# Newton's step for the norms of Q and K on POOL, and another order on VectorE and ScalarE, in a stack of local attention layers

## The chip, the core and the metric

One NeuronCore of a Trainium2 chip runs the whole program in one launch. It has TensorE (matmuls into PSUM), VectorE, ScalarE and POOL (GpSimd) with an instruction stream each, and SP, which here issues nearly all DMAs. The engines meet through semaphores only. The metric is the device time of one execution in microseconds.

## The reference

Seven stages are applied to `x` (2 x 1024 rows of 128): window attention, a mixture of experts, causal attention, the mixture again, an attention with contextual positions, then a stack of six local attention layers with feed-forward layers, a linear attention, and the same stack a second time. The change lies in the two stacks. One layer of a stack, shortened:

```python
def l2norm(t):
    return t / jnp.maximum(jnp.linalg.norm(t, axis=-1, keepdims=True), 1e-12)
...
def attn_layer(x, Wqkv, qs, ksc, Wo):
    q, k, v = jnp.split(x @ Wqkv, 3, -1)        # 16 heads of 64
    q = l2norm(q) * qs
    k = l2norm(k) * ksc
    q = q * cos * scale + rotate_half(q) * sin * scale
    k = k * cos * inv + rotate_half(k) * sin * inv
    out = local_attention(q, k, v)              # windows of 32, each sees itself and the one before
    return out @ Wo
def ffn_layer(x, g, bln, W1, b1, W2, b2):
    xn = (x - mu) / jnp.sqrt(var + 1e-05) * g + bln
    a, gate = jnp.split(xn @ W1 + b1, 2, -1)
    return a * gelu(gate) @ W2 + b2
for i in range(6):
    x = attn_layer(shift_tokens(x), ...) + x
    x = ffn_layer(shift_tokens(x), ...) + x
```

`shift_tokens` moves half of the columns down by one row.

## The kernel before

A stack (`local_stack`, called once as `l_` and once as `m_`) works on 16 tiles of 128 rows for 6 layers, so on 96 tiles, and on 24 groups of four tiles for the feed-forward part. Everything is float32.

All engines run the same loop over a step `s`, written out by hand for each engine; there is no planner, and the order of the calls in an engine's loop is the order of its queue. In step `s` TensorE computes the scores of tile `s`, projects Q and K of tile `s + 2` and V of tile `s`, turns the scaled Q and K of tile `s + 1`, and multiplies the weights of tile `s - 1` with V. `phase(s, k)` is the group whose part number `k` falls into step `s`, or None; each part comes every fourth step. The steps named in what follows:

- `s % 4 == 1`, measured: at its end VectorE takes mean and variance of a group (`statistics`), and POOL raises the variance to -1/2 (`root`).
- `s % 4 == 2`, widened ("wide"): VectorE makes the shift of the norm (`middle`, L1531), ScalarE applies it in four activations (`normalise`, L1391), TensorE turns it (`norm_turn4`, transposes recorded at L1147 under the tile `xn`), ScalarE applies gain and shift (`copy_norm`, L1399), and at the end of the step TensorE does the widening matmuls (`up`, L1272 and L1273) between gelus and gates.
- `s % 4 == 3`, narrowed ("narrow"): TensorE multiplies back (`down`, L1280), VectorE adds.
- `s % 4 == 0`: the result of the group is turned for the next layer.

The norms of Q and K take three engines. VectorE sums the squares of tile `s + 2` in step `s` (`square_sums`, L1501). In the next step ScalarE makes a first root through Ln and Exp (`first_roots`, L1328 and L1330), VectorE does one step of Newton's method on it (`last_roots`, three operations on 128x32, L1447 to L1453), and POOL scales Q and K (L1590, L1584), before it adds the rotated halves of the tile behind (`add`, L1604) and normalises the weights (L1609). V goes from PSUM to SBUF on ScalarE (`copy_v`, L1367) and from there by ten DMAs of SP into `V2` in the layout that `values` needs.

TensorE's order in a step: `scores` (L1160, L1166), `weights_turn`, `project_q` (L1187), `values` (L1220), `project_k` (L1194), `norm_turn4` if wide, `output_turn`, `project_v` (L1202), `down` if narrow, the turns of Q and K, `output` (L1251), `up` if wide. The transposes all have line L1147 and are told apart by their tiles: `Pm` weights, `xn` norm, `O` outputs, `QR` and `KR`.

ScalarE's order before the change: `first_roots`, `normalise` if wide, the copy of the turned weights (`weights_turned`, L1342), `exponents` (L1336), `values_out` (the copy of O, L1356), the squares of Q and K (L1350), `copy_norm`, and so on. The squares of K wait for `project_k`, the copy of O for `values`, `values` for the copy of the turned weights and for the DMAs of V.

VectorE's order: `last_roots`, `middle` if wide, `softmax` (L1460 to L1465), rotation of Q (L1481, L1484), `sums`, rotation of K, `square_sums`, and the additions and gates.

Of the kernel before, what the change touches and what calls it, by code (L numbers as in the profile page):

```python
# [9 lines left out]
ALU = mybir.AluOpType  # L10
# [43 lines left out]
def build(nc, t, out):  # L54
    ctx = ExitStack()
    with ctx:
        te, ve, ac, gp, sp = nc.tensor, nc.vector, nc.scalar, nc.gpsimd, nc.sync
# [12 lines left out]
        V, G = Chain(ve, dve_own), Chain(gp, pool_own)  # L70
# [1007 lines left out]
        NL, FG = NT * DEPTH, NG * DEPTH  # L1078

        def local_stack(tag):  # L1080
            with ExitStack() as own:
# [242 lines left out]
                def act():  # L1324
# [85 lines left out]
                    for s in range(-2, 4 * FG + 8):  # L1410
                        widened, xT = phase(s, 6), phase(s, 8)
                        if 0 <= s + 1 < NL:
                            first_roots(s + 1)
                        if widened is not None:
                            normalise(widened)
                        if 1 <= s <= NL:
                            weights_turned(s - 1)
                        if 0 <= s < NL:
                            exponents(s)
                        if 1 <= s <= NL:  # L1420
                            values_out(s - 1)
                        if s + 2 < NL:
                            squares(s + 2, 0)
                            squares(s + 2, 1)
                        if widened is not None:
                            copy_norm(widened)
                        if 1 <= s <= NL:
                            output_turned(s - 1)
                        if 0 <= s < NL:
                            copy_v(s)  # L1430
                        if xT is not None and xT < FG - NG:
                            copy_x(xT + NG, xT % NG)
                        if 0 <= s + 1 < NL:
                            turned(s + 1, 0)
                            turned(s + 1, 1)
                        if widened is not None:
                            ac.preload_act_table(ACT.Gelu)
                            for c in range(3):
                                gelu(widened, c)
                            if s < NL:  # L1440
                                ac.preload_act_table_set("natural_log_exp_and_others")

                def dve():
                    def last_roots(n):
                        ve.wait_ge(y0_out, n + 1)
                        V.wait()
                        V.step(ve.scalar_tensor_tensor(itm[:, :], y0[:, :], -0.5, y0[:, :], ALU.mult, ALU.mult))  # L1447
                        V.wait()
                        V.step(ve.tensor_tensor(itm[:, :], itm[:, :], ssq[:, :], ALU.mult))
                        V.wait()  # L1450
                        if n >= 2:
                            ve.wait_ge(kr_out, n - 1)
                        ve.scalar_tensor_tensor(rn[:, n % 2, :], itm[:, :], 1.5, y0[:, :], ALU.add, ALU.mult).then_inc(rn_out)  # L1453

                    def softmax(n):
                        banks = [PS[:, 4 + r, :].rearrange("p (c k) -> p c k", c=8) for r in range(2)]
                        ve.wait_ge(sim_mm, n + 1)
# [95 lines left out]
                        norm_apply(g, X, group(Y, g), turned=False)  # L1553
                    for s in range(-2, 4 * FG + 8):
                        widened, narrowed, measured = phase(s, 6), phase(s, 7), phase(s, 5)
                        if 0 <= s + 1 < NL:
                            last_roots(s + 1)
                        if widened is not None:
                            middle(widened)
                        if 0 <= s < NL:  # L1560
                            softmax(s)
                        if s + 2 < NL:
                            rotate(s + 2, 0)
                        if 0 <= s < NL:
                            sums(s)
                        if s + 2 < NL:
                            rotate(s + 2, 1)
                            square_sums(s + 2)
                        if narrowed is not None:
                            down_add(narrowed)  # L1570
                        if 1 <= s <= NL:
                            output_add(s - 1)
                        if widened is not None:
                            for c in range(3):
                                gate(widened, c)
                        if measured is not None:
                            statistics(measured)

                def pool():
                    def scale_k(n):  # L1580
                        kr = KR[:, n % 2, :, :]
                        gp.wait_ge(rn_out, n + 1)
                        gp.wait_ge(ak_out, n + 1)
                        gp.tensor_tensor(kr, kr, over(rn[:, n % 2, LH:], 2, [P, LH, LD]), ALU.mult).then_inc(kr_out)  # L1584

                    def scale_q(n):
                        qr = QR[:, n % 2, :, :]
                        gp.wait_ge(rn_out, n + 1)
                        gp.wait_ge(aq_out, n + 1)
                        gp.tensor_tensor(qr, qr, over(rn[:, n % 2, 0:LH], 2, [P, LH, LD]), ALU.mult).then_inc(qr_out)  # L1590

                    def keep_halo(n):
                        gp.wait_ge(r_copy, 4 * n)
                        gp.wait_ge(sim_mm, n - 1)
                        if n % TB:
                            m = gp.tensor_copy(kT[:, :, 0:LW], kT[:, :, 2 * P:LW + 2 * P])
                        else:
                            m = gp.memset(kT[:, :, 0:LW], 0.0)
                        m.then_inc(halo_out)

                    def add(n, c):
                        R, U = ((QR, UQ), (KR, UK))[c]
                        gp.wait_ge((rq_out, rk_out)[c], n + 1)
                        gp.tensor_tensor(R[:, n % 2, :, :], R[:, n % 2, :, :], U[:, :, :], ALU.add).then_inc((aq_out, ak_out)[c])  # L1604

                    def normalise_weights(n):
                        pm = Pm[:, n % 2, :, :, :].rearrange("p c r k -> p (c r) k")
                        gp.wait_ge(rsum_out, n + 1)
                        gp.tensor_tensor(pm, pm, over(rs[:, :], 2, [P, 16, 2 * LW]), ALU.mult).then_inc(pn_out)  # L1609

                    def root(g):
                        gp.wait_ge(fvar_out, g + 1)
                        gp.tensor_tensor(frs[:, :], frs[:, :], minus_half[:, 0:4], ALU.pow).then_inc(froot_out)

                    def rotary(l):
                        par = l % 2
                        gp.wait_ge(w_rot, 96 * (l + 1))
                        for r, scale in ((0, qs), (2, ks)):
                            table = rot[:, par, r, :, :]
                            gp.tensor_tensor(table, table, over(scale[:, par, :], 1, [P, TB, LD]), ALU.mult)  # L1620
                            for k in range(2):
                                lo, hi = k * HALF, (1 - k) * HALF
                                table = rot[:, par, r + 1, :, lo:lo + HALF]
                                m = gp.tensor_tensor(table, table, over(scale[:, par, hi:hi + HALF], 1, [P, TB, HALF]), ALU.mult)
                        m.then_inc(rot_out)

                    for g in range(NG):
                        norm_root(g)
                    rotary(0)
                    for s in range(-2, 4 * FG + 8):  # L1630
                        if 0 <= s + 1 < NL:
                            scale_q(s + 1)
                            scale_k(s + 1)
                        if s >= 1 and (s + 1) % 2 == 0 and s + 1 < NL:
                            keep_halo(s + 1)
                        if s + 2 < NL:
                            add(s + 2, 0)
                        if 0 <= s < NL:
                            normalise_weights(s)
                        if s + 2 < NL:  # L1640
                            add(s + 2, 1)
                        measured = phase(s, 5)
                        if measured is not None:
                            root(measured)
                        if s % NT == 8 and layer(s) + 1 < DEPTH:
                            rotary(layer(s) + 1)
# [165 lines left out]
```

## Time and profile before

| | |
|---|---|
| median of 3 runs | 4961.51 us (4959.02 to 4965.56) |
| the profiled execution | 4970.1 us |
| its span, first to last instruction | 4968.8 us |
| mean granted clock of TensorE | 0.914 |
| TensorE busy | 4006.8 us, 81% |
| VectorE busy | 3360.8 us, 68% |
| ScalarE busy | 2481.8 us, 50% |
| POOL busy | 2316.7 us, 47% |

The stack `l_` runs from about 1030 to 2895 us of the span, the stack `m_` from about 3064 us to the end. A timeline is read row by row: start, length of the row from its first to its last instruction, engine, line, operation, what is written and read, how many instructions; in brackets the idle time of the engine ahead of it and what ended it. "issue" means that the engine waited for nothing that the profile shows.

### The profile page before, as it was taken

What the parts mean: (1) busy time and instruction counts of PE and PEld (TensorE: products, weight loads), DVE (VectorE), ACT (ScalarE), POOL (GpSimd) and SP (SyncE); (2) the same over time, 40 slices, a digit from 0 to 9 for tenths busy, and PEclk for the clock granted to TensorE, in tenths of its full rate; (3) what the DMA queues carried; (4) which work ended last, traced back from release to release, by engine and by line L of the source; (5) the groups of instructions that cost most, each with busy time, mean ns of one, the idle gap of its engine ahead of it and who ended that gap; (6) DMA issues with size and microseconds to landing.
All of it is one profiled execution on the core that took longest, in us unless ns stands there. A gap on an engine that the chain in (4) does not pass through costs nothing. (4 is left out here: it accounts for less than half of the span.)

```text
span 4968.8 us, 157975 instructions
## 1 busy us (share of the span) xinstructions
PE 4006.8 (81%) x67048; PEld 2757.9 (56%) x67048; DVE 3360.8 (68%) x6085; ACT 2481.8 (50%) x4381; POOL 2316.7 (47%) x1283
## 2 busy tenths in 40 slices
PE   6868557449999999999988833899899898889886
PEld 3445345236666666666666622566666666666664
DVE  6759338667777777777777536777777767767773
ACT  2323113136666666666666501566666566666553
POOL 3211001046556565566555402665655655655552
PEclk8769779779999999999999955999999999999998
DMA  0000000023233332323322201232323223222221
GB/s 13 1 29 1 9 29 1 5 57 79 73 77 77 77 79 61 86 71 77 79 66 57 64 9 31 73 78 70 82 65 76 76 70 81 68 75 75 57 62 50
DMA packets 307771, 281.37 MB, mean 57 GB/s; under 512 B 158840, under 2 KB 205568, under 8 KB 307072
## 3 DMA queue, kind: packets, MB, share of 16 engines
q1 hardware_dynamic: 307072, 271.25, 21.4%
q8 instruction: 536, 8.78, 0.7%
q14 instruction: 163, 1.34, 0.1%
HBM read 56.14 MB, written 1.05 MB: 12 GB/s over the span
## 5 line engine op out<-in xcount | busy, mean ns | idle before, releaser
L1604 POOL TENSOR_TENSOR m_QR<-m_QR,m_UQ 128x1024 f32<-128x1024 f32 x96 | 226.7, 2361 | 253.0 <-DVE m_UQ L1484 253.0
L1604 POOL TENSOR_TENSOR l_QR<-l_QR,l_UQ 128x1024 f32<-128x1024 f32 x96 | 226.8, 2362 | 237.5 <-DVE l_UQ L1484 237.5
L1590 POOL TENSOR_TENSOR l_QR<-l_QR,l_rn 128x1024 f32<-128x1024 f32 x96 | 182.8, 1904 | 322.2 <-DVE l_rn L1453 322.2
L1590 POOL TENSOR_TENSOR m_QR<-m_QR,m_rn 128x1024 f32<-128x1024 f32 x96 | 182.7, 1903 | 318.7 <-DVE m_rn L1453 318.7
L124 POOL TENSOR_TENSOR rstd<-rstd,minus_half 128x4 f32<-128x4 f32 x40 | 41.8, 1045 | 521.5 <-DVE rstd L120 521.5
L1604 POOL TENSOR_TENSOR m_KR<-m_KR,m_UK 128x1024 f32<-128x1024 f32 x96 | 227.8, 2373 | 116.2 <-DVE m_UK L1484 116.2
L1604 POOL TENSOR_TENSOR l_KR<-l_KR,l_UK 128x1024 f32<-128x1024 f32 x96 | 227.7, 2372 | 97.3 <-DVE l_UK L1484 97.3
L1220 PE MATMUL PS<-m_V,m_pT 64*32 64x64 f32 x12288 | 151.4, 228 | 97.1 <-issue 44.0
L1220 PEld LDWEIGHTS PS<-m_V,m_pT 64*32 64x32 f32 x12288 | 131.3, 106 | 175.6 <-issue 111.8
L1501 DVE TENSOR_REDUCE l_ssq<-l_sq 128x16 f32<-128x1024 f32 x192 | 224.1, 1208 | 0.0
L1501 DVE TENSOR_REDUCE m_ssq<-m_sq 128x16 f32<-128x1024 f32 x192 | 224.1, 1208 | 0.0
L1481 DVE TENSOR_TENSOR m_KR<-PS,m_rot 128x1024 f32<-128x1024 f32 x96 | 117.6, 1225 | 156.7 <-ACT m_sq L1350 156.7
L1220 PEld LDWEIGHTS PS<-l_V,l_pT 64*32 64x32 f32 x12288 | 130.2, 106 | 165.1 <-issue 86.0
L1220 PE MATMUL PS<-l_V,l_pT 64*32 64x64 f32 x12288 | 149.1, 227 | 87.5 <-ACT l_pT L1342 32.6
L1350 ACT ACTIVATE m_sq<-PS 128x1024 f32<-128x1024 f32 x192 | 189.5, 1030 | 45.1 <-DVE m_UQ L1484 27.7
L1350 ACT ACTIVATE l_sq<-PS 128x1024 f32<-128x1024 f32 x192 | 189.3, 1029 | 43.8 <-DVE l_UQ L1484 24.6
L1194 PE MATMUL PS<-l_wqkv,XNT 128*128 128x512 f32 x384 | 203.4, 653 | 8.8 <-issue 7.5
L1481 DVE TENSOR_TENSOR l_KR<-PS,l_rot 128x1024 f32<-128x1024 f32 x96 | 117.6, 1225 | 137.3 <-ACT l_sq L1350 137.3
L1194 PE MATMUL PS<-m_wqkv,XNT 128*128 128x512 f32 x384 | 206.2, 662 | 4.8 <-issue 3.5
L1512 DVE TENSOR_TENSOR XN<-PS,XN 128x128 f32<-128x128 f32 x192 | 56.0, 292 | 215.7 <-PE PS L1251 215.7
L1342 ACT COPY m_pT<-PS 128x512 f32<-128x512 f32 x192 | 103.1, 584 | 189.2 <-PE PS L1147 188.9
L1609 POOL TENSOR_TENSOR l_Pm<-l_Pm,l_rs 128x1024 f32<-128x1024 f32 x96 | 183.1, 1908 | 23.4 <-DVE l_rs L1494 23.4
(377 smaller groups left out, 11943.0 us busy)
## 6 DMA issues: line engine op xcount, KB each, us to landing
l_V<-l_Vt SPq DMA_DIRECT2D x576, 128.0 KB
m_V<-m_Vt SPq DMA_DIRECT2D x576, 128.0 KB
l_V<-l_Vt SPq DMA_DIRECT2D x384, 64.0 KB
m_V<-m_Vt SPq DMA_DIRECT2D x384, 64.0 KB
l_wqkv<-l_wqkv_dram SPq DMA_DIRECT2D x72, 128.0 KB, 2.4
m_wqkv<-l_wqkv_dram SPq DMA_DIRECT2D x72, 128.0 KB, 2.4
l_rot<-l_rot_dram SPq DMA_DIRECT2D x24, 256.0 KB, 3.6
m_rot<-l_rot_dram SPq DMA_DIRECT2D x24, 256.0 KB, 3.6
```

The costliest lines, as they stand in the source:

```text
L124: gp.tensor_tensor(rstd[:, g % 2, :], rstd[:, g % 2, :], minus_half[:, 0:4], ALU.pow).then_inc(rstd_out)
L1194: m = te.matmul(PS[:, 2 + b, :], tile_T(n), weights(n, INNER + b * 512, INNER + (b + 1) * 512), start=True, stop=True)
L1220: m = te.matmul(PS[LW * w:LW * (w + 1), 6 + r, c * LD:(c + 1) * LD], pT[64 * r:64 * r + 64, c, LW * w:LW * (w + 1)], V2[64 * r:64 * r + 64 ...
L1342: ac.copy(pT[:, 4 * b:4 * b + 4, :].rearrange("p c q -> p (c q)"), PS[:, 6 + b, :]).then_inc(wT_out)
L1350: ac.activation(sq[:, c, :], flat(2 * c, 2 * c + 2), ACT.Square).then_inc(sq_out)
L1481: ve.tensor_tensor(R[:, n % 2, :, :], src, over(rot[:, par, 2 * c, i, :], 1, [P, LH, LD]), ALU.mult)
L1501: ve.tensor_reduce(ssq[:, c * LH:(c + 1) * LH], sq[:, c, :].rearrange("p (h d) -> p h d", d=LD), AX, ALU.add).then_inc(ssr_out)
L1512: ve.tensor_tensor(Y[:, i, :], PS[:, 5, 0:D], Y[:, i, :], ALU.add).then_inc(y_add)
L1590: gp.tensor_tensor(qr, qr, over(rn[:, n % 2, 0:LH], 2, [P, LH, LD]), ALU.mult).then_inc(qr_out)
L1604: gp.tensor_tensor(R[:, n % 2, :, :], R[:, n % 2, :, :], U[:, :, :], ALU.add).then_inc((aq_out, ak_out)[c])
L1609: gp.tensor_tensor(pm, pm, over(rs[:, :], 2, [P, 16, 2 * LW]), ALU.mult).then_inc(pn_out)
```

## The change

`last_roots` moves from VectorE to POOL, where it stands ahead of the scalings of Q and K; VectorE's three operations become four there. VectorE's step opens with `softmax`, and `middle` comes behind the rotation of Q. ScalarE calls `normalise` behind the squares of Q and K, just ahead of `copy_norm`, instead of ahead of the copy of the turned weights. The orders of TensorE and of SP stay as they are.

```diff
@@ act
                         if 0 <= s + 1 < NL:
                             first_roots(s + 1)
-                        if widened is not None:
-                            normalise(widened)
                         if 1 <= s <= NL:
                             weights_turned(s - 1)
@@
                             squares(s + 2, 0)
                             squares(s + 2, 1)
                         if widened is not None:
+                            normalise(widened)
                             copy_norm(widened)
@@ dve
-                    def last_roots(n):
-                        ve.wait_ge(y0_out, n + 1)
-                        V.wait()
-                        V.step(ve.scalar_tensor_tensor(itm[:, :], y0[:, :], -0.5, y0[:, :], ALU.mult, ALU.mult))
-                        V.wait()
-                        V.step(ve.tensor_tensor(itm[:, :], itm[:, :], ssq[:, :], ALU.mult))
-                        V.wait()
-                        if n >= 2:
-                            ve.wait_ge(kr_out, n - 1)
-                        ve.scalar_tensor_tensor(rn[:, n % 2, :], itm[:, :], 1.5, y0[:, :], ALU.add, ALU.mult).then_inc(rn_out)
@@
-                        if 0 <= s + 1 < NL:
-                            last_roots(s + 1)
-                        if widened is not None:
-                            middle(widened)
                         if 0 <= s < NL:
                             softmax(s)
                         if s + 2 < NL:
                             rotate(s + 2, 0)
+                        if widened is not None:
+                            middle(widened)
@@ pool
+                    def last_roots(n):
+                        r = rn[:, n % 2, :]
+                        gp.wait_ge(y0_out, n + 1)
+                        if n >= 2:
+                            gp.wait_ge(kr_out, n - 1)
+                        G.step(gp.tensor_tensor(itm[:, :], y0[:, :], y0[:, :], ALU.mult))
+                        G.wait()
+                        G.step(gp.tensor_tensor(itm[:, :], itm[:, :], ssq[:, :], ALU.mult))
+                        G.wait()
+                        G.step(gp.tensor_scalar(itm[:, :], itm[:, :], -0.5, 1.5, ALU.mult, ALU.add))
+                        G.wait()
+                        gp.tensor_tensor(r, itm[:, :], y0[:, :], ALU.mult).then_inc(rn_out)
@@
                         if 0 <= s + 1 < NL:
+                            last_roots(s + 1)
                             scale_q(s + 1)
                             scale_k(s + 1)
```

## Rows read from the trace of the kernel before

**Rows 1.** The page, busy time of each engine with its share of the span

```profile
PE 4006.8 (81%) x67048; PEld 2757.9 (56%) x67048; DVE 3360.8 (68%) x6085; ACT 2481.8 (50%) x4381; POOL 2316.7 (47%) x1283
```

**Rows 2.** Waits: who waited for whom, us in total, times, longest

```profile
PE PS L1220 <- issue: 68.9, 45, 3.2
...
PE PS L1220 <- ACT l_pT L1342: 32.6, 20, 2.3
...
PE PS L1220 <- ACT m_pT L1342: 29.7, 20, 3.6
...
PE PS L1202 <- ACT m_sq L1350: 7.1, 23, 1.8
PE PS L1202 <- ACT l_sq L1350: 6.0, 19, 1.9
...
DVE l_mx L1460 <- PE PS L1166: 88.4, 46, 4.1
```

**Rows 3.** Wide steps: stretch, length, busy us of each engine, granted clock, DMA

```profile
2142.31:2164.10 21.79, 19.77 (x336) 12.77 (x335) 15.65 (x27) 14.18 (x24) 11.36 (x6) 1.00 0.44 110
...
sum 540.31, PE 478.05 PEld 305.47 DVE 352.86 ACT 325.80 POOL 256.31; mean PE 20.78 PEld 13.28 DVE 15.34 ACT 14.17 POOL 11.14
...
3663.28:3686.42 23.14, 21.16 (x335) 13.53 (x334) 15.63 (x27) 14.26 (x24) 11.34 (x6) 0.93 0.30 79
...
sum 551.39, PE 482.99 PEld 307.73 DVE 353.54 ACT 325.72 POOL 256.27; mean PE 21.00 PEld 13.38 DVE 15.37 ACT 14.16 POOL 11.14
```

**Rows 4.** Timeline of the wide step at 2142.31, VectorE

```profile
2144.00 1.86 DVE L1531 SCALAR_TENSOR_TENSOR l_fmid<-l_fmv,l_frs 128x4 f32<-128x4 f32 x1 [0.58 <-POOL l_frs L1613]
2145.78 1.27 DVE L1460 TENSOR_REDUCE l_mx<-PS 128x8 f32<-128x512 f32 x2
```

**Rows 5.** The same step, ScalarE

```profile
2145.89 1.65 ACT L1391 ACTIVATE xn<-l_xsh,l_fmid,l_frs 128x128 f32<-128x128 f32 x4 [4.73 <-DVE l_fmid L1531]
...
2150.14 1.07 ACT L1356 COPY l_O<-PS 128x512 f32<-128x512 f32 x2 [0.60 <-PE PS L1220]
2151.11 1.98 ACT L1350 ACTIVATE l_sq<-PS 128x1024 f32<-128x1024 f32 x2
```

**Rows 6.** The same step, TensorE

```profile
2144.74 1.88 PE L1187 MATMUL PS<-l_wqkv,XNT 128*128 128x512 f32 x4
2148.64 1.47 PE L1220 MATMUL PS<-l_V,l_pT 64*32 64x64 f32 x128 [2.02 <-ACT l_pT L1342]
...
2151.86 0.60 PE L1147 MATMUL PS<-ident,xn 128*128 128x128 f32 x4
...
2154.89 1.04 PE L1147 MATMUL PS<-ident,l_QR 128*128 128x128 f32 x8
```

**Rows 7.** Timelines: V copied, values released by its transfer; last, V before 2142.31

```profile
2045.25 1.01 ACT L1367 COPY l_Vt<-PS 128x1024 f32<-128x1024 f32 x1 [0.56 <-PE PS L1202]
...
2056.32 1.48 PE L1220 MATMUL PS<-l_V,l_pT 64*32 64x64 f32 x128 [1.67 <-DMA l_V<-l_Vt]
...
3491.09 1.02 ACT L1367 COPY m_Vt<-PS 128x1024 f32<-128x1024 f32 x1 [0.56 <-PE PS L1202]
...
3501.33 1.45 PE L1220 MATMUL PS<-m_V,m_pT 64*32 64x64 f32 x125 [0.53 <-DMA m_V<-m_Vt]
...
2137.26 1.01 ACT L1367 COPY l_Vt<-PS 128x1024 f32<-128x1024 f32 x1 [0.60 <-PE PS L1202]
```

**Rows 8.** Timeline of the narrow step at 2164.10, TensorE

```profile
2172.77 1.98 PE L1202 MATMUL PS<-l_wqkv,XNT 128*128 128x512 f32 x4 [0.21 <-ACT l_sq L1350]
```

**Rows 9.** POOL's groups by form (busy us, mean ns); last, its timeline

```profile
L1613 POOL TENSOR_TENSOR l_frs<-l_frs,minus_half 128x4 f32<-128x4 f32 x24 | 24.4, 1018 | 86.5 <-DVE l_frs L1526 81.8 <-issue 4.7
...
L1624 POOL TENSOR_TENSOR m_rot<-m_rot,m_qs 128x256 f32<-128x256 f32 x12 | 8.5, 730 | 0.0
...
L1620 POOL TENSOR_TENSOR m_rot<-m_rot,m_qs 128x512 f32<-128x512 f32 x6 | 7.6, 1272 | 0.0
...
2145.80 1.90 POOL L1584 TENSOR_TENSOR l_KR<-l_KR,l_rn 128x1024 f32<-128x1024 f32 x1
```

## The prediction

> **What bounds the kernel now.** I read the page first, for the shares of the engines: TensorE is busy 81% of the span, VectorE 68%, ScalarE 50%, POOL 47% [rows 1]. That average covers seven stages, and the change touches two of them, the stacks `l_` and `m_`, so the second view is the list of TensorE's waits. Three of them matter here: before the matmuls of `values` (L1220) TensorE waited 32.6 and 29.7 us for ScalarE's copy of the turned weights, before `project_v` (L1202) 6.0 and 7.1 us for ScalarE's squares, and before L1220 another 68.9 us for nothing but its own instructions [rows 2]. No other engine shows up as a bound of the whole stack; the steps of the stack run at TensorE's pace, and what counts is which waits TensorE meets.
>
> The third view is the busy time and granted clock of one kind of step. In four steps there is one "wide" step, in which a group of four tiles is normalised, turned and widened for the feed-forward layer, and behind it one "narrow" step. The wide steps with index 6 to 94 are 23 in each stack; they sum to 540.31 and 551.39 us, 23.7 us each, while an undisturbed one takes 21.79 [rows 3]. In 22 of the 46 the granted clock is under 1.00, as in the one at 3663.28 with 0.93. (1 - clock) times length, summed over the 46 rows, is 50 us: that is what the lower of the two clock levels (1.2 instead of 2.4 GHz) costs in these steps.
>
> The fourth view is the timeline of one undisturbed wide step, engine by engine. VectorE: `middle` (L1531), an operation on 128x4, takes 1.86 us from 2144.00, as long as POOL's scaling of Q next to it, and the softmax (L1460) opens behind it at 2145.78 [rows 4]. ScalarE: `normalise` (L1391) waits for that until 2145.89 and takes 1.65 us; the copy of the turned weights is queued behind it [rows 5]. TensorE: `project_q` ends at 2146.62, and `values` starts at 2148.64, 2.02 us idle, released by that copy. From there on it runs without a gap: `norm_turn4` at 2151.86, the turn of Q at 2154.89 [rows 6]. So the wait that the change attacks is real: 2.02 us in a step that comes 46 times.
>
> **The change, part by part.**
> *Weights copied before the norm.* With `normalise` out of its way, ScalarE's copy of the turned weights is ready before `project_q` ends, and the 2.02 us would go. But what is late next is the transfer of V. In the steps before the wide one `values` is already released by it: V was copied at 2045.25 + 1.01 = 2046.26 and `values` started at 2056.32, 10.06 us later; in the other stack 3492.11 and 3501.33, 9.22 us [rows 7]. For our wide step V is copied at 2138.27 [rows 7], so it is there between 2147.49 and 2148.33, against 2148.64 now. The gain is 0.3 to 1.15 us; I take 0.7, near the middle.
>
> *Norm behind the squares.* TensorE's order is unchanged: `norm_turn4` stands straight behind `project_k` and waits for `normalise`. ScalarE now issues `normalise` behind the squares of K, and these wait for `project_k`. So TensorE must idle at `norm_turn4` while ScalarE does the squares and then the norm. In the step shown the squares end at 2151.11 + 1.98 = 2153.09; 1.65 us of `normalise` behind that gives 2154.74 [rows 5], and `norm_turn4` started at 2151.86 [rows 6]: 2.88 us of new wait. Queued behind the waiting instruction are the turn of the outputs, `project_v`, the turns of Q and K, `output` and the widening matmuls, so the whole rest of the step moves. An earlier `values` moves both ends of the wait alike, because ScalarE's work from the copy of O to the squares starts when `values` ends. Per wide step: 2.88 - 0.7 = 2.18 us, times 46 = +100 us.
>
> *VectorE opens with the softmax.* `middle` and the three root operations leave the front of the step. In the wide step that is what makes the 0.7 us above possible. In the narrow step it brings the rotation of Q and so the squares forward, and the wait of `project_v` (0.21 us in the step shown, [rows 8]) goes: 42 waits, 13.1 us together [rows 2], -13 us. In the other two steps of four the softmax is released by the scores already (46 waits in a stack of 96 steps [rows 2]) and nothing is gained. `middle`, now behind the rotation of Q, is needed by `normalise` only about 3 us later; if an addition of POOL holds it, that costs nothing here.
>
> *Newton's step on POOL.* Four operations on 128x32. No row shows one. Multiplications on POOL took 730 ns for 256 and 1272 ns for 512 columns [rows 9], a line of 2.12 ns a column over 188 ns; for 32 columns that is 0.26 us, four make 1.0, with their waits some 1.4 us. From below nothing bounds it but zero; from above the power on 128x4 with 1.02 us [rows 9], so 4.1 us. In the wide step POOL's scaling of K ends at 2145.80 + 1.90 = 2147.70 [rows 9], and the turn of Q that needs the scaled Q starts at 2154.89 [rows 6]: 7 us of cover, enough for either end, and POOL is busy 11.36 of 21.79 us [rows 3]. Queued behind the four on POOL are the scalings of Q and K, the halo and the additions; the change moves no DMA, and SP's queue is as before. I take nothing. Without that cover it would be up to 4 us in each step.
>
> *The clock.* The new gap of 2.9 us is longer than the one of 2.0 us it replaces, and dense work stands behind it. Gaps of 2.0 us alone, or with a stall of the instruction stream beside them, are followed by the low clock in 22 of 46 wide steps. I take 6 in 10 for the new one. Its price is that of the wide step at 3663.28: 0.07 x 23.14 = 1.6 us. That makes 28 x 1.6 = +45 us. Of the 50 us lost now I take half as gone with the shorter wait ahead of `values`, -25. Net +20; the ends are -50 (no fall at all) and +76 (a fall in all 46, the old ones staying).
>
> The Trainium skill, page "TensorE: Matmul & The Clock Gate", section "Why this matters for your kernels", warns of idle gaps between bursts of matmuls that are longer than this one; by it the clock would stay up behind the new gap. The trace is against taking that as it stands, since gaps of 2.0 us had the low clock behind them. What it would give is the first rival.
>
> **Sum.** +100 - 13 + 20 = +107 us. The profiled execution took 4970.1 us, with 4968.8 us of span; it lies 8.6 us above the median of the three runs, which makes no difference to a sum of some 2%. Against the median: 4961.5 + 107 = 5069, I say 5070. Lower end: a gain of 1.15 us at `values`, 13 at `project_v` and no low clock at all: (2.88 - 1.15) x 46 - 13 - 50 = +17, 4978. Upper end: 0.3 us at `values`, nothing at `project_v`, a fall in every wide step: (2.88 - 0.3) x 46 + 76 = +195, 5156.
>
> **Rivals.**
> 1. *The clock stays up.* The new wait is there, but no stretch at 1.2 GHz follows it, and the old ones go too: +100 - 13 - 50 = +37, 4998 us. For it: the new gap stands alone, while many old falls have two gaps close together. Against it: it is longer than any gap that had the low clock behind it alone.
> 2. *Faster: the new gap feeds the instruction stream.* TensorE stalls 68.9 us for its own instructions at L1220 [rows 2]. If a wait of 2.9 us in each wide step lets the stream run ahead so far that these stalls go, and the clock stays up, the sum is +37 - 69 = -32, 4930 us; it decides from 37 of the 69 us on. Against it: the stalls lie ahead of the gap in their step, and a dozen us of dense work lie between the gap and the next scores.
> 3. *POOL becomes the bound.* At 2 us for each of the four operations the scaled Q would come 1 us after TensorE asks for it, in all of some 190 steps: +190 more, 5260 us. It decides from 1.75 us an operation; the dearest row is at 1.02.
> 4. *No change.* The wait at `norm_turn4` would have to be no longer than what is saved. ScalarE's order forbids it, unless the squares and the norm together took under 1 us. 4961 us.
>
> **How the numbers follow.** Forecast 0.75, clock stays up 0.14, instruction stream 0.05, POOL 0.03, no change 0.03. A measurement of this kernel can't tell less than 0.2%, some 10 us, from no change. Faster 0.05, same 0.04 (no change and a part of the first rival's lower edge), slower 0.91. The range from 4980 to 5155 takes in the two ends and the first rival, and leaves out the others, a tenth.
>
> **What would show it.** Right: in the changed kernel's list of TensorE's waits a new entry, the turn of the norm (L1147) waiting for ScalarE's `xn`, some 2.9 us in about 44 places, and no wait of L1220 for the weights' copy but more for V's transfer; `middle` at 0.2 us or behind an addition; POOL's share up by some 5 points; wide steps of 24 us and more. Wrong: `norm_turn4` running straight behind `project_k`, or a granted clock of 1.00 in nearly all wide steps; or turns of Q that wait for POOL.

## The result and the profile after

The changed kernel takes 5045.23 us, median of four runs (5040.25 to 5063.23), against 4962.72 us of the kernel before: a ratio of 1.0173, with a 95% interval of 1.0147 to 1.0199. It is 1.7% slower, some 82 us. Its profiled execution took 5040.25 us, 70 us more than that of before; the sums below are made against these 70 us. In the code after, Newton's four operations are L1571 to L1577 on POOL, `middle` is L1519, POOL's scalings of Q and K are L1589 and L1583; the lines named on ScalarE and TensorE are as before.

The page, busy time of the engines (before: [rows 1]):

```profile
PE 4015.9 (80%) x67048; PEld 2766.4 (55%) x67048; DVE 3201.0 (64%) x5509; ACT 2498.6 (50%) x4381; POOL 2495.1 (50%) x2051
```

VectorE lost 160 us of work and POOL took 178, and the kernel became slower by 70: work moved between these two engines says nothing on the time. TensorE's busy time hardly moved, so what came is waiting. Its waits (releaser: us in total, times, longest; before: [rows 2]):

```profile
PE PS L1147 <- ACT xn L1391: 151.9, 48, 15.0
...
PE PS L1220 <- issue: 57.3, 42, 2.4
...
PE PS L1220 <- DMA l_V<-l_Vt: 47.4, 37, 4.2
...
PE PS L1220 <- DMA m_V<-m_Vt: 39.4, 29, 3.8
...
PE PS L1166 <- issue: 25.0, 14, 2.2
...
PE PS L1147 <- POOL m_QR L1589: 4.3, 1, 4.3
...
PE PS L1220 <- ACT l_pT L1342: 0.8, 1, 0.8
```

The same view of the kernel before has these lines, which did not stand among its rows:

```profile
PE PS L1147 <- ACT xn L1391: 30.0, 2, 15.0
PE PS L1220 <- DMA l_V<-l_Vt: 29.9, 20, 4.6
...
PE PS L1220 <- DMA m_V<-m_Vt: 23.3, 18, 3.8
```

The first line is the new wait. Two of its 48 places, 15 us each, are the last groups of the two stacks and were there before; 46 places with 121.9 us came with the change, 2.65 us each. The wait of `values` (L1220) for ScalarE's copy, 62.3 us in [rows 2], is down to 0.8 us in each stack. In its place `values` waits 33.6 us more for V: 47.4 + 39.4 against 29.9 + 23.3.

The wide steps 6 to 94 (stretch, length, busy us of each engine with instructions, granted clock, DMA share and GB/s; before: [rows 3]): one with the clock down for a part of it, one with it up all through, and the sums of the 23 in each stack:

```profile
1250.43:1276.26 25.83, 21.71 (x335) 13.87 (x334) 13.54 (x24) 14.67 (x24) 12.30 (x10) 0.93 0.37 93
...
2156.10:2180.28 24.18, 20.11 (x335) 12.74 (x334) 13.54 (x24) 14.46 (x24) 12.31 (x10) 1.00 0.37 91
...
sum 582.39, PE 484.72 PEld 310.30 DVE 304.62 ACT 332.44 POOL 278.06; mean PE 21.07 PEld 13.49 DVE 13.24 ACT 14.45 POOL 12.09
...
sum 603.10, PE 491.84 PEld 310.50 DVE 304.48 ACT 332.47 POOL 277.93; mean PE 21.38 PEld 13.50 DVE 13.24 ACT 14.46 POOL 12.08
```

The 46 wide steps take 42.1 + 51.7 = 93.8 us longer. In 27 of them the granted clock is under 1.00 (22 before), and (1 - clock) times length comes to 64 us (50 before). All 46 have the new gap.

The timeline of the wide step at 2156.10, TensorE (before: [rows 6]):

```profile
2158.63 1.88 PE L1187 MATMUL PS<-l_wqkv,XNT 128*128 128x512 f32 x4
2161.94 1.49 PE L1220 MATMUL PS<-l_V,l_pT 64*32 64x64 f32 x128 [1.43 <-DMA l_V<-l_Vt]
2163.36 1.99 PE L1194 MATMUL PS<-l_wqkv,XNT 128*128 128x512 f32 x4
2167.99 0.66 PE L1147 MATMUL PS<-ident,xn 128*128 128x128 f32 x4 [2.65 <-ACT xn L1391]
```

and ScalarE in the same step (before: [rows 5]):

```profile
2158.39 1.07 ACT L1342 COPY l_pT<-PS 128x512 f32<-128x512 f32 x2 [3.44 <-PE PS L1147]
...
2163.47 1.07 ACT L1356 COPY l_O<-PS 128x512 f32<-128x512 f32 x2 [2.32 <-PE PS L1220]
2164.42 1.98 ACT L1350 ACTIVATE l_sq<-PS 128x1024 f32<-128x1024 f32 x2
2166.30 1.64 ACT L1391 ACTIVATE xn<-l_xsh,l_fmid,l_frs 128x128 f32<-128x128 f32 x4
```

Read together: the weights are copied by 2159.46, before `project_q` ends at 2160.51, and still `values` starts only at 2161.94, because V comes then. `project_k` ends at 2165.35; ScalarE is in the squares until 2166.40 and in the norm until 2167.94, and at 2167.99 TensorE goes on. The squares and the norm, which used to lie on two sides of `values`, now stand in a row ahead of an instruction behind which all of TensorE's step is queued.

POOL in the same step:

```profile
2157.74 0.23 POOL L1571 TENSOR_TENSOR l_itm<-l_y 128x32 f32<-128x32 f32 x1
2158.05 0.25 POOL L1573 TENSOR_TENSOR l_itm<-l_itm,l_ssq 128x32 f32<-128x32 f32 x1
2158.39 0.22 POOL L1575 TENSOR_SCALAR l_itm<-l_itm 128x32 f32<-128x32 f32 x1
2158.68 0.25 POOL L1577 TENSOR_TENSOR l_rn<-l_itm,l_y 128x32 f32<-128x32 f32 x1
2159.02 1.90 POOL L1589 TENSOR_TENSOR l_QR<-l_QR,l_rn 128x1024 f32<-128x1024 f32 x1
```

From the first of the four operations to the scaling of Q are 1.28 us. And VectorE (before: [rows 4]):

```profile
2162.89 0.15 DVE L1519 SCALAR_TENSOR_TENSOR l_fmid<-l_fmv,l_frs 128x4 f32<-128x4 f32 x1
```

`middle` takes 0.15 us here, where it took 1.86.

### The profile page after: what moved, and what is told of

The parts are those of the page before. It is cut to its first block and busy times, and to the rows that moved or that the text cites. A ratio compares the mean times of both kernels' runs of the same rounds, so it can differ in the third digit from the quotient of the medians.

```text
span 5038.9 us, 157975 instructions
## 1 busy us (share of the span) xinstructions
PE 4015.9 (80%) x67048; PEld 2766.4 (55%) x67048; DVE 3201.0 (64%) x5509; ACT 2498.6 (50%) x4381; POOL 2495.1 (50%) x2051
## 5 line engine op out<-in xcount | busy, mean ns | idle before, releaser
L1448 DVE TENSOR_REDUCE m_mx<-PS 128x8 f32<-128x512 f32 x192 | 123.6, 686 | 180.4 <-PE PS L1166 180.4
L1342 ACT COPY l_pT<-PS 128x512 f32<-128x512 f32 x192 | 103.5, 589 | 262.0 <-PE PS L1147 261.8
L1448 DVE TENSOR_REDUCE l_mx<-PS 128x8 f32<-128x512 f32 x192 | 123.7, 686 | 169.1 <-PE PS L1166 164.0
L1220 PEld LDWEIGHTS PS<-m_V,m_pT 64*32 64x32 f32 x12288 | 129.4, 105 | 161.2 <-issue 91.0
L1220 PE MATMUL PS<-m_V,m_pT 64*32 64x64 f32 x12288 | 149.7, 226 | 82.6 <-issue 42.2
L1220 PEld LDWEIGHTS PS<-l_V,l_pT 64*32 64x32 f32 x12288 | 130.0, 106 | 140.1 <-DMA l_V<-l_Vt 81.5
L1220 PE MATMUL PS<-l_V,l_pT 64*32 64x64 f32 x12288 | 148.5, 228 | 63.8 <-DMA l_V<-l_Vt 47.4
L1356 ACT COPY m_O<-PS 128x512 f32<-128x512 f32 x192 | 103.1, 589 | 193.6 <-PE PS L1220 193.6
L1194 PE MATMUL PS<-m_wqkv,XNT 128*128 128x512 f32 x384 | 194.0, 628 | 5.0 <-issue 3.7
L1194 PE MATMUL PS<-l_wqkv,XNT 128*128 128x512 f32 x384 | 193.2, 625 | 5.9 <-issue 4.3
```

The source lines that it names most:

```text
L1194: m = te.matmul(PS[:, 2 + b, :], tile_T(n), weights(n, INNER + b * 512, INNER + (b + 1) * 512), start=True, stop=True)
L1220: m = te.matmul(PS[LW * w:LW * (w + 1), 6 + r, c * LD:(c + 1) * LD], pT[64 * r:64 * r + 64, c, LW * w:LW * (w + 1)], V2[64 * r:64 * r + 64 ...
L1342: ac.copy(pT[:, 4 * b:4 * b + 4, :].rearrange("p c q -> p (c q)"), PS[:, 6 + b, :]).then_inc(wT_out)
L1356: ac.copy(O[:, :, r, :], PS[:, 6 + r, :].rearrange("p (c d) -> p c d", d=LD)).then_inc(ov_out)
L1448: V.step(ve.tensor_reduce(mx[:, r, :], banks[r], AX, ALU.max))
```

## The experiments

Theory: the late norm is the whole loss, through TensorE's new wait and, to a smaller part, the low clock behind it; Newton's step on POOL costs nothing. Rivals: POOL's new operations delay the scaled Q and K (the third rival); the order of VectorE costs something. All ratios are to the kernel before. For the comparison of clocks, "clock loss" is (1 - clock) times length, summed over the 46 wide steps.

**The late norm, taken away and done alone.** The first kernel is the change with `middle` and `normalise` at their old places; Newton's step stays on POOL.

```diff
--- the changed kernel, act
                             first_roots(s + 1)
+                        if widened is not None:
+                            normalise(widened)
...
                         if widened is not None:
-                            normalise(widened)
                             copy_norm(widened)
--- dve
+                        if widened is not None:
+                            middle(widened)
                         if 0 <= s < NL:
...
                             rotate(s + 2, 0)
-                        if widened is not None:
-                            middle(widened)
```

> Newton's step on POOL as in the changed kernel, but the norm's shift is again ahead of the softmax on VectorE and the norm again ahead of the copy of the turned weights on ScalarE. Theory (the slowdown is the wait of the norm's turn for ScalarE, POOL's part costs nothing): no such wait; the shift meets operations of 0.25 us on POOL and not one of 1.90, so it takes under 0.5 us, the softmax of a wide step opens some 1.5 us earlier, the values wait for V's transfer, the wait of project_v in the narrow step stays away: 4963 - 46 x 0.7 - 20 - some 20 of clock = about 4890 us, ratio 0.985. Rival (POOL's part costs): slower than before, 5000 us and more, with turns of Q or K that wait for POOL.

4870.76 us, ratio 0.9823 (0.9797 to 0.9849): 1.8% faster than before, and 174 us faster than the change. Its waits:

```profile
PE PS L1220 <- issue: 55.0, 42, 2.4
...
PE PS L1220 <- DMA l_V<-l_Vt: 46.4, 37, 4.3
...
PE PS L1220 <- DMA m_V<-m_Vt: 40.3, 31, 3.8
...
PE PS L1147 <- ACT xn L1391: 30.0, 2, 15.0
```

its wide steps:

```profile
sum 507.44, PE 463.85 PEld 297.03 DVE 305.32 ACT 324.90 POOL 278.26; mean PE 20.17 PEld 12.91 DVE 13.27 ACT 14.13 POOL 12.10
...
sum 517.11, PE 468.19 PEld 298.94 DVE 305.84 ACT 326.11 POOL 278.26; mean PE 20.36 PEld 13.00 DVE 13.30 ACT 14.18 POOL 12.10
```

and all 24 of `middle` in a stack (duration in ns, least, median, greatest; first and last start):

```profile
L1520 DVE SCALAR_TENSOR_TENSOR l_fmid<-l_fmv,l_frs x24: 164/200/202, 1179.9 to 2829.4; 128x4 f32<-128x4 f32 x24
```

The waits at L1220 are those of the changed kernel within a few us, so everything that the change gains at `values` is kept; only the wait at `norm_turn4` is gone, and the time falls by 174 us (by 160 us between the two profiled executions). Of the 46 wide steps 10 have a clock under 1.00, a clock loss of 17 us. The wait comes to 122 us and the clock to 64 - 17 = 47; the wide steps became 161 us shorter. `middle` takes 0.20 us although it stands where it took 1.86. So `normalise` ahead of the copy of the weights does no harm; what did harm before was that `middle` came late.

The second kernel is the kernel before with `normalise` moved and nothing else.

```diff
--- the kernel before, act
-                        if widened is not None:
-                            normalise(widened)
...
                         if widened is not None:
+                            normalise(widened)
                             copy_norm(widened)
```

> The kernel before with one edit: the norm behind the squares on ScalarE. Theory: TensorE waits some 2.6 us for the norm at its turn in each of some 46 wide steps; the softmax still opens late, so the rotation of Q and the squares come some 0.5 us later than in the changed kernel and the wait of project_v in the narrow steps is back: 5070 to 5090 us, ratio 1.022 to 1.026, slower than the whole change. Rival (the slowdown comes from POOL or VectorE's order): near 4963.

5064.34 us, 1.0214 (1.0189 to 1.0238).

```profile
PE PS L1147 <- ACT xn L1391: 159.6, 48, 15.0
...
PE PS L1202 <- ACT m_sq L1350: 7.5, 23, 2.3
...
PE PS L1202 <- ACT l_sq L1350: 6.1, 20, 1.9
```

One line moved gives the whole loss and 19 us more, for the waits of `project_v` (L1202) stay as in [rows 2], and the narrow steps as long as before. Both kernels came out near what the theory gave; the rival that POOL or VectorE's order costs something is out. The wait of `values` for the copy is down to 0.8 us in each stack here too, so the late norm alone cures it.

**The wait hidden instead of removed.** The changed kernel with `norm_turn4` behind the turn of the outputs and `project_v` on TensorE, and `copy_norm` behind `copy_v` on ScalarE; `normalise` stays late.

```diff
--- the changed kernel, pe
-                        if widened is not None:
-                            norm_turn4(s, widened)
...
                             project_v(s)
+                        if widened is not None:
+                            norm_turn4(s, widened)
--- act
                             normalise(widened)
-                            copy_norm(widened)
...
                             copy_v(s)
+                        if widened is not None:
+                            copy_norm(widened)
```

> The changed kernel with the norm's turn on TensorE behind the turn of the outputs and the projection of V, and ScalarE's copy of it behind its copy of V. The norm is then ready when TensorE comes to it. Theory: the wait falls from 2.65 to under 0.3 us and the low clock behind it goes: 5045 - 46 x 2.5 - some 40 of clock = about 4890 us, ratio 0.985. Rival (the wait covers another one that then shows, V's transfer or the widening): over 5000.

4881.63 us, 0.9845 (0.9823 to 0.9866). Its first line of that wait:

```profile
PE PS L1147 <- ACT xn L1391: 30.1, 2, 15.0
```

The norm is as late as in the change, and all but 11 us of the 174 come back: what costs is not the place of `normalise` on ScalarE but that TensorE's order did not follow it. The turn of the outputs and `project_v` need nothing of ScalarE that isn't there. Their rows are 1.04 and 1.88 us long, but they overlap their neighbours: by starts (2168.48, 2169.35 and 2171.07 in the change) they take 2.59 us, nearly the length of the wait. In this kernel `norm_turn4` still comes 0.25 us later behind `project_v`, on the mean, than the turn of Q does in the first experiment; over 46 steps that makes about 11 us. The clock loss of its wide steps is 17 us, as in the first experiment.

**Why `values` was late before.** The kernel before with one swap on VectorE.

```diff
--- the kernel before, dve
-                        if 0 <= s + 1 < NL:
-                            last_roots(s + 1)
                         if widened is not None:
                             middle(widened)
+                        if 0 <= s + 1 < NL:
+                            last_roots(s + 1)
```

> The kernel before with one edit: in a wide step VectorE makes the norm's shift ahead of the root operations, so while POOL is idle. Theory (the shift takes 1.86 us because POOL's scaling of Q holds what both read through): it takes 0.2 us, the softmax of the wide step opens 1.1 us earlier, the norm ends earlier, the values wait for V's transfer and no longer for the weights: 4963 - 46 x 0.7 - some 20 of clock = about 4910 us, ratio 0.99; the narrow steps as before. Rival (the operation is slow by itself): it takes 1.86 us still and the time is that of before.

4893.51 us, 0.9869 (0.9842 to 0.9896), a somewhat larger gain than expected.

```profile
L1531 DVE SCALAR_TENSOR_TENSOR l_fmid<-l_fmv,l_frs x24: 161/163/166, 1178.7 to 2837.9; 128x4 f32<-128x4 f32 x24
```

In the kernel before, POOL was at the scaling of Q just then:

```profile
2143.94 1.90 POOL L1590 TENSOR_TENSOR l_QR<-l_QR,l_rn 128x1024 f32<-128x1024 f32 x1
```

`middle` has two inputs in SBUF. Ahead of `last_roots` it runs before this scaling can start, and takes 0.16 us; behind it, it started at 2144.00, 0.06 us after the scaling, took 1.86 and ended at 2145.86 [rows 4], 0.02 us after the scaling's end. The rival that the operation is slow by itself is out. The Trainium skill, page "SBUF — State Buffer", section "Who interferes with whom", says that a VectorE instruction with two SBUF inputs contends with a GpSimd instruction that reads SBUF, and that the order of issue decides which of the two is blocked; these rows agree. Beside short operations of POOL, as in the first experiment, it takes 0.20. The waits for V in this kernel are 46.9 and 37.7 us, so V is the next bound here too. What the first experiment has over this one, 4893.51 - 4870.76 = 23 us (12.5 between the profiled executions), is the narrow step: the waits of `project_v` for the squares, 7.1 and 6.3 us here, are not there, and its 44 narrow steps from 7 to 91 take 776.5 us in place of 796.0. The wide steps are equal, 1024.6 and 1024.1 us.

**The clock alone.** The changed kernel, with 22 transposes of the identity into the bank of `norm_turn4` just ahead of its wait, so that TensorE works while ScalarE does squares and norm.

```diff
--- the changed kernel, pe
                     def norm_turn4(s, g):
-                        te.wait_ge(xnorm_out, g + 1)
                         te.wait_ge(ms_out, 2 * min(s + 1, NL))
                         at_ge(te, f_add, g)
+                        for k in range(22):
+                            te.transpose(PS[:, 4, k % 4 * P:(k % 4 + 1) * P], ident[:, :], ident[:, :])
+                        te.wait_ge(xnorm_out, g + 1)
```

> The changed kernel with 22 transposes of the identity on TensorE in the gap ahead of the norm's turn, into a bank that the turn overwrites. They take some 2.4 us of a gap of 2.65 us, so the order of events stays, and TensorE is busy there. Theory (the gap also costs by the low clock behind it): the wide steps keep a granted clock near 1.00, where the changed kernel has about 109 us of them at the lower level; half of most of that comes back, 35 to 50 us: 5000 us, ratio to before 1.008 to 1.010. Rival (the clock falls for other reasons, or costs nothing there): 5045 us or more, ratio 1.017.

5015.72 us, 1.0108 (1.0087 to 1.0128): 30 us less than the change, for work whose result nobody reads.

```profile
sum 571.61, PE 523.75 PEld 352.73 DVE 304.03 ACT 330.69 POOL 278.40; mean PE 22.77 PEld 15.34 DVE 13.22 ACT 14.38 POOL 12.10
...
sum 571.06, PE 521.82 PEld 351.92 DVE 304.36 ACT 331.06 POOL 278.37; mean PE 22.69 PEld 15.30 DVE 13.23 ACT 14.39 POOL 12.10
```

```profile
PE PS L1166 <- issue: 59.3, 33, 2.3
...
PE PS L1147 <- ACT xn L1393: 35.7, 46, 12.6
```

The wide steps are 42.8 us shorter than in the change (1142.67 against 1185.49), and 7 of 46 have a clock under 1.00, with a clock loss of 12 us instead of 64: the idle gap, not the late norm as such, brings the clock down. (Time at the lower level is twice the clock loss: some 127 us in the wide steps of the change, where the expectation has 109.) The gain is not the whole 52 us, because the added instructions have a price of their own: the scores (L1166) wait 59.3 us for TensorE's own instructions instead of 25.0. The 30 us are therefore a lower bound for what the clock costs in the change, as far as the filling gained nothing else; no row shows that it did.

**POOL's cover.** The changed kernel with eight more multiplications on 128x32 behind Newton's third operation, 2.6 us more in each step.

```diff
--- the changed kernel, pool
                         G.wait()
+                        for _ in range(8):
+                            G.step(gp.tensor_tensor(r, itm[:, :], y0[:, :], ALU.mult))
+                            G.wait()
                         gp.tensor_tensor(r, itm[:, :], y0[:, :], ALU.mult).then_inc(rn_out)
```

> The changed kernel with eight more multiplications on 128x32 behind Newton's step on POOL, some 2.7 us more in each step, three times its length. Theory (seven us of cover ahead of the turns of Q and K): no change from the changed kernel, 5045 us within 0.4%, no waits of the turns for POOL in a plain step. Rival (POOL's part is on the path): up to 2.7 us in each of 190 steps, 5500 us.

5048.35 us, 1.0178 (1.0154 to 1.0202), against 1.0173 of the change.

```profile
PE PS L1147 <- POOL m_QR L1592: 6.9, 1, 6.9
```

Three times as many operations change nothing. Only the first step of a stack, where nothing covers POOL, shows them: the wait for the scaled Q is 6.9 us instead of 4.3, so one such operation with its own wait is 2.6 / 8 = 0.32 us. The third rival is out. This run shows two things more. POOL's scalings come later here and meet `middle` at its new place:

```profile
L1519 DVE SCALAR_TENSOR_TENSOR l_fmid<-l_fmv,l_frs x24: 151/780/1889, 1181.0 to 2916.0; 128x4 f32<-128x4 f32 x24
```

It takes up to 1.89 us again, and the wait for the norm stays at 152.4 us: behind the rotation of Q a held `middle` costs nothing, as the prediction expected. And the wide steps have a clock loss of 50 us, where the change, with the same order on TensorE, had 64. So a clock loss from one profile is sure only to some 15 us.

**What is late next.** The changed kernel with only five of the ten DMAs that carry V. This leaves out half of V's transfers and so a part of the attention.

```diff
--- the changed kernel, sp
-                        for r in range(2):
+                        for r in range(1):
--- pe, values
-                        te.wait_ge(v_spread, 160 * (n + 1))
+                        te.wait_ge(v_spread, 80 * (n + 1))
```

(`copy_v` waits for 80 in the same way, and the half of `V2` that nobody fills is set to zero once.)

> The changed kernel with only five of the ten transfers of V per tile; the second half of each pair of heads reads zeros or old values, so that part of the attention is left out. Theory (behind the copy of the weights, V's transfer is what the values wait for): the waits of the values for it go, 0.8 us in a wide step and 0.7 us in the step before it, while the wait for the norm stays at 2.65 us: 5045 - 48 x 1.5 = about 4970 us, ratio 1.00 to 1.005. Rival (the values wait for something else at the same time): above 5020 us.

4952.8 us, 0.9979 (0.9968 to 0.999).

```profile
PE PS L1147 <- ACT xn L1391: 153.1, 48, 15.0
...
PE PS L1220 <- issue: 43.9, 42, 2.1
```

The waits for V, 86.8 us in the change, are down to one of 1.5 us, and the time falls by 92 us, a little more than expected; the wait for the norm is as before. So V's transfer is what `values` meets once the copy of the weights is early, and it stands in the way in the steps ahead of the wide ones too: the 46 wide steps are 41.6 us shorter and those with `s % 4 == 1` 25.9. The other 25 us were not placed; some 6 of them lie ahead of the first scores of the first stack.

## Why the prediction was right

The forecast was 5070 us; 5045 were measured, inside the range, and the mechanism is the one it named. Step by step, in us against the kernel before, over both stacks:

| step of the sum | forecast | measured | from |
|---|---|---|---|
| new wait at `norm_turn4` | +132 (46 x 2.88) | +121.9 (46 x 2.65) | line L1147 <- `xn` |
| `values` earlier | -32 (46 x 0.7) | -39 | lines of L1220 |
| `project_v` and the rest of the narrow step | -13 | about -22 | length of narrow steps |
| clock | +20 | +14 | clock loss 64 against 50 |
| Newton on POOL | 0 | 0 | experiment with more operations |
| sum | +107 | +75 | profiled pair: +70 |

*Values.* The waits of L1220 for the copies fell by 62.3 - 1.6 = 60.7, those for V rose by 33.6, those for its own instructions fell from 68.9 to 57.3: -38.7 us, or 0.84 a wide step (the mean start of `values` after the scores came forward by 0.75 us in one stack and 0.56 in the other, against 0.7 forecast). The 2.02 us that the prediction gives to a step that comes 46 times belong to the step shown: 62.3 us in 40 places are 1.56 each. The sum does not use them; its 0.7 goes by V. That V would take over at once was read from the steps ahead of the wide one [rows 7], and it did: in the step shown a wait of 1.43 us for V stands where 2.02 us for the copy stood [rows 6].

*The new wait.* In us this term is the furthest off, by 10. ScalarE's norm begins 0.10 us before the row of the squares ends (2166.30 and 2166.40). And `project_k` ends 2165.35 - 2163.43 = 1.92 us behind `values`, where the forecast set the start of `norm_turn4` in [rows 6], 2151.86 - 2150.11 = 1.75 us behind it: another 0.17. From the end of the norm to TensorE's start are 0.05 us more than reckoned. That is 0.22 of the 0.23 us; over 46 steps the term is 10.6 us smaller. But the 0.17 is a matter of what is counted. The list counts idle time from the end of the row ahead, and a row that waits for nothing starts before that end:

```profile
2150.04 1.98 PE L1194 MATMUL PS<-l_wqkv,XNT 128*128 128x512 f32 x4
```

Before, `project_k` ended at 2152.02, and `norm_turn4` started at 2151.86 [rows 6], 1.82 us behind the start of `project_k`. In the change that distance is 2167.99 - 2163.36 = 4.63 us. So TensorE's instruction came 2.81 us later, against 2.88 forecast: by starts the term was right, and the list's 121.9 us are some 7 too few. With these the table's sum is 82, 12 above the profiled pair, within the 15 us to which the clock loss is sure.

*The narrow step.* The wait of `project_v` for the squares went, 13.1 us to 3.8. The narrow steps became 0.47 us shorter on the mean, 18.20 to 17.69 and 18.04 to 17.61 us, some 22 us over 46 steps. The listed wait accounts for 9 of them; the rest lies at the same place. The narrow step before and after, the turn of the outputs, `project_v` ([rows 8] for before) and `down`:

```profile
2171.52 1.04 PE L1147 MATMUL PS<-ident,l_O 128*128 128x128 f32 x8
2174.59 2.84 PE L1280 MATMUL PS<-l_w,l_hT 128*128 128x128 f32 x24
...
2187.75 1.04 PE L1147 MATMUL PS<-ident,l_O 128*128 128x128 f32 x8
2188.62 1.88 PE L1202 MATMUL PS<-l_wqkv,XNT 128*128 128x512 f32 x4
2190.34 2.84 PE L1280 MATMUL PS<-l_w,l_hT 128*128 128x128 f32 x24
```

From the turn of the outputs to `project_v` it was 2172.77 - 2171.52 = 1.25 us and is 0.87; from there to `down` it was 1.82 and is 1.72. A wait that the list gives as 0.21 us cost 0.48. The forecast took the listed 13 us for the whole term, and it is 22; the first and the fourth experiment, which differ in Newton's place, bear the size out with 19.5 us between their narrow steps.

*The clock.* The forecast was made of two parts: -25 for the old falls and +45 for the new ones. The first experiment, which has the early `values` but not the new gap, has a clock loss of 17, so the old falls were 33; from there to the change are 47. Both parts had about their size. Their difference, +14, is no larger than the 15 us that one profile leaves open, so that it lies near the +20 is in part luck. (The forecast's upper end for the clock, +76, is 46 x 1.6 = 74 by its own price.) The changed versions fall into two groups, by the gap alone: with it a clock loss of 64 (the change), 59 (norm moved alone), 50 (more of Newton) and 61 (half of V), without it 17, 17 and 20 (the first, third and fourth experiment) and 12 (the gap filled). The kernel before, with its older and shorter gaps, has 50. The first rival, a clock that stays up, is out: 4998 us would have needed it in nearly all wide steps, and 27 of 46 have it lower. The rule of the Trainium skill that stands beside that rival (page "TensorE: Matmul & The Clock Gate", section "Why this matters for your kernels") warns only of gaps longer than these; by it there would be no price, and the gap of 2.65 us cost some 30 us at least. The trace decides.

*The other rivals.* The second rival, an instruction stream that runs ahead in the gap, would have taken the stalls of L1220 from 68.9 to nothing; they went to 57.3, and 55.0 without the gap, so the gap fed nothing. The third is settled by the eight more operations; POOL's share rose by 3 points, where the prediction looked for some 5, for the four operations are 0.95 us of busy time in the step shown. The fourth, no change, needed a wait no longer than what is saved: 121.9 against 39 and 22.

*What the prediction didn't see* is the gain that lay in the change. It read `middle` at 1.86 us beside POOL's scaling [rows 4] and booked the 0.7 us to the late norm. The runs show that the same gain comes with `normalise` where it was: once Newton's short operations stand between `middle` and the scaling of Q, or `middle` is ahead of Newton's, ScalarE has the shift 1.7 us sooner. The change had two cures for one wait, and the second one opened a new wait. The fastest version here is the first experiment, 4870.76 us, 1.8% below the kernel before.

## What to carry to other kernels

When an instruction is moved back on one engine, look for who waits for it, and what stands behind that waiter on an engine that runs in order: here moving one norm cost 2%, and moving its consumer back behind two more parts of the step as well took nearly all of that away. Before a wait is cured by a new order, ask why its releaser is late: an operation of 0.16 us that takes 1.86 is held by something, and one swap was worth 1.3%. Forecast a removed wait by what is ready next, not by its length: of 61 us, 34 came back as a wait for V. And count a wait by starts: a listed 0.21 us cost 0.48.

## What the runs showed that was not expected

Work that only fills a gap of TensorE is not free even where TensorE would idle: 22 more small transposes in a wide step, 1056 in the kernel, brought the stalls of the scores for TensorE's own instructions from 25.0 to 59.3 us, in 33 places instead of 14. And still they paid, by 30 us, through the granted clock. An operation of POOL on 128x32 takes 0.22 to 0.25 us, and 0.32 with the wait on the one before it, close to the line that was drawn through 256 and 512 columns [rows 9].
